# Merging batch 4's projection, spreading the bias row by a matmul, and reordering the queues in an eight-batch FFN kernel

## The diff under test

Batch 4 joins the batches whose matrix W + coeff x sign is formed first. The bias is loaded as one row of 2 KB through GpSimd's queue instead of a broadcast of 256 KB through SyncE's, spread over the partitions by one float32 matmul with a row of ones, and copied to SBUF by ScalarE. Nine matmuls on zeros run instead of twelve. The order of calls changes on every engine; behind the parts shown it changes in the same manner, in small steps (neighbouring calls exchanged).

```diff
-M_TYPE = (5, 6, 7)
-LESS_C = (5, 6, 7)
+M_TYPE = (4, 5, 6, 7)
+LESS_C = (4, 5, 6, 7)
...
+        bias_row = at("bias_row", [1, D], o_u)
+        ones = at("ones", [1, P], o_u + 2048)
...
 # SyncE
-            def load_bias():
-                sp.dma_start(bias[:, :], b_d.partition_broadcast(P)).then_inc(s_bias_in, 16)
...
             load_x(0)
-            load_x(1)
             load_w(2)
             load_w(3)
+            load_x(1)
             load_coeff()
             load_mask(0)
-            load_bias()
+            load_mask(1)
             load_x(2)
+            load_gate(0)
             load_x(3)
-            load_gate(0)
-            load_mask(1)
+            load_mask(4)
             load_mask(2)
+            load_mask(3)
+            load_gate(1)
             load_x(4)
-            load_gate(1)
-            load_mask(3)
-            load_x(5)
-            load_mask(4)
             load_gate(2)
             load_mask(5)
-            load_mask(6)
-            load_gate(3)
+            load_x(5)
+            load_x(7)
             load_x(6)
             load_gate(4)
+            load_gate(3)
+            load_mask(6)
             load_mask(7)
...
 # GpSimd
+            def load_bias():
+                nc.gpsimd.dma_start(bias_row[:, :], b_d.unsqueeze(0)).then_inc(s_bias_in, 16)
+            def make_ones():
+                nc.gpsimd.memset(ones[:, :], 1.0).then_inc(s_ones, 1)
...
             clear_zeros()
+            make_ones()
+            load_bias()
             make_ident()
             split_w(2)
             make_sign(0, 1)
+            make_sign(1, 1)
             gate_lo(0)
-            make_sign(1, 1)
             make_sign(2, 1)
             make_sign(3, 1)
             gate_lo(1)
-            make_sign(4, 1)
...
 # ScalarE
+            def take_bias():
+                a.wait_ge(s_spread, 1)
+                nc.scalar.copy(bias[:, :], q[1][:, :]).then_inc(s_bias, 1)
...
             split_x(0)
-            split_x(1)
             split_w(0)
             split_w(1)
             split_w(2)
             split_w(3)
+            take_bias()
+            split_x(1)
+            less_c(4, 0)
+            less_c(4, 1)
+            split_x(2)
+            gate_hi(0)
+            split_x(3)
+            m_high(4, 0)
             less_c(5, 0)
-            less_c(5, 1)
-            split_x(2)
-            split_x(3)
-            gate_hi(0)
+            m_high(4, 1)
             split_hT(0)
...
 # VectorE (add_bias and evacuate_h wait for s_bias in place of s_bias_in)
             split_x(0)
-            split_x(1)
             split_w(0)
             split_w(1)
+            split_w(3)
+            split_x(1)
             scale_coeff()
-            split_w(3)
+            add_bias(0)
             make_sign(0, 0)
+            make_sign(1, 0)
+            add_bias(1)
             split_x(2)
-            add_bias(0)
-            make_sign(1, 0)
             add_sign(0)
-            add_bias(1)
+            split_x(3)
+            make_m(4, 0)
+            make_m(4, 1)
+            m_low(4, 0)
             make_sign(2, 0)
-            split_x(3)
+            add_sign(1)
             add_bias(2)
-            add_sign(1)
+            make_sign(3, 0)
+            m_low(4, 1)
...
 # TensorE
+            def spread_bias():
+                pe.wait_ge(s_ones, 1)
+                pe.wait_ge(s_bias_in, 16)
+                nc.tensor.matmul(q[1][:, :], ones[:, :], bias_row[:, :], start=True, stop=True).then_inc(s_spread, 1)
...
-            warm_up(12)
+            warm_up(9)
+            spread_bias()
             project_w(0)
             project_w(1)
             project_sign(0)
-            project_w(2)
             project_sign(1)
             transpose_h(0)
+            project_w(2)
             project_w(3)
             transpose_h(1)
             project_sign(2)
             project_sign(3)
             transpose_h(2)
-            project_w(4)
+            p1_early(1)
+            p1_early(0)
             transpose_h(3)
-            project_sign(4)
-            p1_early(0)
-            p1_early(1)
+            project(4)
             p1_late(0)
             p1_late(1)
             p1(2)
+            transpose_h(4)
             p2(0)
-            transpose_h(4)
             project(5)
...
             p1(7)
+            project(7)
             p2(6)
-            project(7)
+            transpose_h(7)
             p1(8)
-            transpose_h(7)
...
```

More of the change, by code:

```diff
@@ L166, in build @@
         s_stored = sem("s_stored")
+        s_bias, s_ones, s_spread = sem("s_bias"), sem("s_ones"), sem("s_spread")
         s_zeros, s_zero, s_ident, s_warm = (sem(n) for n in ("s_zeros", "s_zero", "s_ident", "s_warm"))
@@ L271, in _ @@
             load_gate(6)
-            load_x(7)
             load_gate(7)
@@ L278, in _ @@
             load_raw(2)
-            load_down()
             load_raw(3)
             load_raw(4)
+            load_down()
             load_raw(5)
@@ L381, in _ @@
             gate_lo(1)
-            make_sign(4, 1)
             s3(0)
             s1(0)
+            s1(1)
             s2(0)
-            s1(1)
             s4(0)
@@ L389, in _ @@
             s2(1)
+            s2(2)
+            s3(1)
             s4(1)
-            s3(1)
+            s4(2)
             s3(2)
-            s2(2)
-            s4(2)
             s1(3)
@@ L397, in _ @@
             s4(3)
+            s1(4)
             s3(3)
-            s1(4)
             s2(4)
+            s4(4)
             s3(4)
-            s4(4)
             s1(5)
+            s2(5)
             s3(5)
-            s2(5)
+            s1(6)
+            s2(6)
             s4(5)
             s3(6)
-            s1(6)
-            s2(6)
             s4(6)
+            ds(0)
+            s3(7)
             s1(7)
-            s3(7)
             s2(7)
-            ds(0)
+            s4(7)
+            s3(8)
             s1(8)
-            s4(7)
             s2(8)
-            s3(8)
             s4(8)
+            s3(9)
+            s1(9)
             ds(1)
-            ds(2)
-            s1(9)
-            s3(9)
             s2(9)
-            s1(10)
             s4(9)
             s3(10)
+            s1(10)
             s2(10)
             s4(10)
+            ds(2)
             ds(3)
@@ L609, in _ @@
             split_w(3)
+            take_bias()
[6 more added lines that the diff above has]
+            m_high(4, 0)
             less_c(5, 0)
-            less_c(5, 1)
-            split_x(2)
-            split_x(3)
-            gate_hi(0)
+            m_high(4, 1)
             split_hT(0)
-            split_x(4)
             split_hT(1)
             gate_hi(1)
+            less_c(5, 1)
+            split_x(4)
+            gate_hi(2)
+            split_hT(2)
+            split_hT(3)
             split_x(5)
-            split_hT(2)
-            gate_hi(2)
-            split_hT(3)
             m_high(5, 0)
+            split_x(6)
             less_c(6, 0)
+            keep_p1(0)
             less_c(6, 1)
-            keep_p1(0)
-            m_high(6, 0)
             m_high(5, 1)
@@ L630, in _ @@
             gate_hi(3)
-            split_x(6)
-            take_hT(4)
+            m_high(6, 0)
             keep_p1(2)
             m_high(6, 1)
+            take_hT(4)
             silu_a(0)
+            silu_a(1)
             less_c(7, 0)
             gate_hi(4)
+            t_high(4)
             less_c(7, 1)
-            t_high(4)
+            keep_p1(3)
+            gate_hi(5)
             m_high(7, 0)
[L641 to L644, removed]
+            split_x(7)
             keep_p1(4)
-            split_x(7)
+            gate_hi(6)
+            take_hT(5)
+            keep_p1(5)
             silu_a(2)
-            gate_hi(6)
-            keep_p1(5)
-            take_hT(5)
             silu_a(3)
@@ L653, in _ @@
             t_high(5)
+            m_high(7, 1)
+            take_hT(6)
             keep_p1(6)
             silu_a(4)
-            take_hT(6)
+            silu_a(5)
+            gate_hi(8)
+            t_high(6)
             keep_p1(7)
-            gate_hi(8)
-            silu_a(5)
+            silu_a(6)
             gate_hi(9)
-            t_high(6)
+            keep_p1(8)
+            take_hT(7)
+            gate_hi(10)
             weights_hi(0)
[L663 to L666, removed]
             keep_p1(9)
             t_high(7)
+            keep_p1(10)
             silu_a(7)
             seed(0)
-            keep_p1(10)
             silu_a(8)
+            silu_a(9)
             take_u2(0)
-            silu_a(9)
-            weights_hi(1)
-            take_u4(0)
             silu_a(10)
             seed(1)
+            take_u4(0)
+            weights_hi(1)
             weights_hi(2)
@@ L682, in _ @@
             seed(2)
+            take_u4(1)
             af0_hi(0)
-            take_u4(1)
             take_u2(2)
+            gate_b(1)
             weights_hi(3)
-            gate_b(1)
+            seed(3)
             take_u4(2)
-            seed(3)
```

(210 more changed lines are left out.)

## What the kernel has to compute

```python
# x (8,128,512), mask (8,512,512) of int32, W (512,512), b (512,), coeff (8,)
# W_gate, W_up (1376,512), W_down (512,1376), all float32
sign = 2 * mask - 1
h = einsum('bsi,oi->bso', x, W) + b + einsum('bsi,bio->bso', x, sign) * coeff[:, None, None]
y = (silu(h @ W_gate.T) * (h @ W_up.T)) @ W_down.T
return x + y
```

## Baseline

| what | value |
|---|---|
| median of three runs | 206.7 us |
| the profiled execution's own time | 206.37 us |
| its span | 204.6 us |
| TensorE matmul busy | 198.9 us, 97%, 888 matmuls |
| TensorE weight loads | 162.8 us, 80% |
| VectorE busy | 158.7 us, 78% |
| ScalarE busy | 116.4 us, 57% |
| GpSimd busy | 64.4 us, 31% |
| granted TensorE clock | 1.00 |
| VectorE busy, 10 to 15 / 15 to 20 / 20 to 25 us | 1.74 / 4.09 / 3.79 us of 5 |
| VectorE busy, 30 to 35 / 35 to 40 / 40 to 45 us | 5.00 / 5.00 / 4.93 us of 5 |
| ScalarE busy, 15 to 20 / 20 to 25 / 35 to 40 us | 0.31 / 3.24 / 4.57 us of 5 |
| DMA rate, 10 to 25 / 35 to 40 us | 404 to 406 / 84 GB/s |

### Profiler output for the unedited kernel

The page is one execution under the profiler, slowest core; times in us unless marked ns, Lnnn a source line. Parts: engine busy times, 40 slices in busy tenths (PEclk is TensorE's granted clock), DMA queues, the critical chain, the costliest instruction groups (busy, mean ns, idle before and its releaser), DMA issues.

```text
span 204.6 us, 2518 instructions
## 1 busy us (share of the span) xinstructions
PE 198.9 (97%) x888; PEld 162.8 (80%) x888; DVE 158.7 (78%) x172; ACT 116.4 (57%) x154; POOL 64.4 (31%) x64
## 2 busy tenths in 40 slices
PE   7899999999999999999999999999999999999994
PEld 5488889888888888888878886888887888888882
DVE  0637799999997725858498699689899978979631
ACT  4570639998787767364756543558357376436000
POOL 2225330004002092845949899620600000000000
PEclk9999999999999999999999999999999999999999
DMA  6899978256341397303223002200000000011232
GB/s 203 304 406 404 404 279 303 84 187 205 103 154 51 116 388 267 104 0 118 91 103 95 9 10 95 106 0 0 2 0 0 3 0 0 0 54 51 103 128 77
DMA packets 8940, 25.59 MB, mean 125 GB/s; under 512 B 1120, under 2 KB 1376, under 8 KB 8800
## 3 DMA queue, kind: packets, MB, share of 16 engines
q1 hardware_dynamic: 8496, 24.78, 33.4%
q10 hardware_dynamic: 432, 0.66, 1.0%
HBM read 23.33 MB, written 2.10 MB: 124 GB/s over the span
## 4 chain that ended last, share of the span: by engine, by line
PE 88%; DVE 4%; DMA 3%; issue 1%; ACT 1%; SPq 1%; DVEq 0%; ACTq 0%
PE q L1134 72%; DMA w<-w_dram 3%; PE q L1149 2%; PE q L1162 2%; PE q L1163 2%; PE q L1143 2%; PE q L1146 2%; DVE w_lo L857 2%; PE q L1192 2%; DVE act L882 2%; PE q L1176 1%; PE q L1177 1%; PE q L1181 1%; SPq L202 0%; DVEq L25 0%
## 5 line engine op out<-in xcount | busy, mean ns | idle before, releaser
L1134 PE MATMUL q<-ft_hi,w_hi 128*128 128x512 f32 x110 | 34.0, 391 | 0.5 <-ACT q L512 0.5
L1134 PE MATMUL q<-ft_lo,w_hi 128*128 128x512 f32 x110 | 33.9, 389 | 0.0
L1134 PE MATMUL q<-ft_hi,w_lo 128*128 128x512 f32 x110 | 33.9, 389 | 0.0
L1134 PEld LDWEIGHTS q<-ft_hi,w_hi 128*128 128x128 f32 x110 | 20.5, 188 | 5.4 <-issue 0.9
L1134 PEld LDWEIGHTS q<-ft_hi,w_lo 128*128 128x128 f32 x110 | 20.6, 188 | 4.3
L857 DVE TENSOR_TENSOR w_lo<-s_raw,w_hi 128x1280 fp32r<-128x1280 f32 x11 | 19.9, 1809 | 5.4 <-ACT w_hi L521 5.4
L1134 PEld LDWEIGHTS q<-ft_lo,w_hi 128*128 128x128 f32 x110 | 20.6, 188 | 4.3
L338 POOL TENSOR_TENSOR s_raw<-s_raw 128x256 f32<-128x256 f32 x11 | 10.4, 946 | 33.7 <-DMA s_raw<-gate_up_dram 33.7
L521 ACT CAST w_hi<-s_raw 128x1280 fp32r<-128x1280 f32 x11 | 14.0, 1269 | 10.1 <-PE q L1134 8.6
L1134 PE MATMUL q<-af_lo,df_hi 128*128 128x512 f32 x70 | 19.5, 390 | 0.0
L1134 PE MATMUL q<-af_hi,df_hi 128*128 128x512 f32 x70 | 19.4, 389 | 0.0
(11 more groups left out here) (119 smaller groups left out, 405.4 us busy)
## 6 DMA issues: line engine op xcount, KB each, us to landing
mask<-mask_dram SPq DMA_DIRECT2D x16, 512.0 KB, 8.1
s_raw<-gate_up_dram SPq DMA_DIRECT2D x11, 512.0 KB, 3.2
g_raw<-gate_up_dram SPq DMA_DIRECT2D x11, 256.0 KB, 5.2
d_raw<-down_dram SPq DMA_DIRECT2D x1, 2816.0 KB, 10.8
xT<-xT_dram SPq DMA_DIRECT2D x8, 256.0 KB, 7.2
yT_dram<-y SPq DMA_DIRECT2D x7, 256.0 KB, 2.0
w<-w_dram ACTq DMA_DIRECT2D x2, 256.0 KB, 4.2
w<-w_dram SPq DMA_DIRECT2D x2, 256.0 KB, 5.9
```

What stands on the lines that cost most here:

```text
L1134: return nc.tensor.matmul(out, stationary, moving, start=start, stop=True, skip_group_check=True)
```

## Expected

The prediction took TensorE, busy for 198.9 of 204.6 us, to bound the kernel. It summed 206.7 - 1.8 (removed products) - 0.4 (start) + 0.6 (new waits) = 205.1 us, range 204.1 to 206.6 us.

## On the chip

Run time went up by 1.0%.

| | before | after |
|---|---|---|
| median of 14 runs | 206.57 us | 209.06 us (207.32 to 211.58) |
| the profiled execution, its span | 206.37, 204.6 us | 211.38, 209.6 us |
| recorded matmuls | 888 | 879 |

The ratio after / before is 1.0101, 95% interval 1.0081 to 1.0121: slower, by about 2 us. The profiled execution of after is one of its longest and belongs to the slow ones (210.5 us and more), which the ratio leaves out; the executions behind the ratio have spans of 205.5 to 207.7 us, and what is read from this profile is an upper size.

The account below looks back on a forecast made before the run.

Parts of the forecast that it names:

- Step 1: TensorE at batch 4: 12 projection products in place of 12 plus 8 save 1.8 us, if nothing new makes TensorE wait.
- Step 2: Mask loads or the crowded 30 to 60 us: mask 3 up to 1.3 us later, 0.6 us of new TensorE waits.
- step 3: TensorE's start: the float32 bias product replaces three warm-up products before the first weights are ready, counted as nothing.
- Step 4: Start: w loaded before the second x and split before the scaling gains up to 0.9 us, counted as 0.4 us.
- The way to the other side: Mask loads and VectorE, full from 30 to 45 us, stall TensorE some 3 us: 207.4 us; slower had chance 0.09.

## Afterwards

### Why the prediction was wrong

**What was forecast.** 205.1 us, faster, from 1.8 us of removed products, 0.4 us at the start and 0.6 us of new waits. It became 209.06 us, ratio 1.0101.

**Main cause.** The first 40 us of the kernel had no room for what the change puts there: of its three parts (the merge, the new bias path, the new orders of calls) each made the kernel some 3 us slower by itself, against the 1.8 us that the merge takes off. With only the new bias path the kernel before took 209.68 us; with only the merge, in the places where its calls were put, 209.73 us; with the new orders and neither of the other two 210.11 us (up to 1.8 us of it a wait for the old bias broadcast, which that order meets earlier); all against 206.6 to 206.7 us. Together they took 209.06 us, so the costs don't add: the parts delay the same stretch. In the full change the blocked queue of loads is what TensorE waits for in the end. With the old bias path put back alone the time stayed at 208.93 us; with the spreading product moved behind the first projection the start ran at full clock, the first sign product came 2.6 us earlier, and the time was 209.93 us, with nothing but loads and signs of masks on the chain of waits from 5 to 28 us. The merge and the new bias path together in the old orders were not run, so how much of the loss in the full change is left without the new orders isn't shown.

**Step 1, "what comes off this stream comes off the end, as long as nothing new makes TensorE wait": the condition failed.** The saving is in the trace: batch 4 runs as 12 products from 32.98 to 35.82 us, and eight fewer are left. But with only the merge, and the DMA rate at 403 to 407 GB/s up to 25 us as before, TensorE was busy for 3.22 and 3.71 of 5 us from 30 to 35 and 35 to 40 us, where it had been busy throughout: it waited for batch 4's matrix and for a copy by ScalarE, both behind a VectorE that was busy without a gap from 26.2 to 38.7 us. The forecast took VectorE's extra work as some 2.5 us net, with one bias step less; that step stays, as the merged product is copied out with the bias added (0.68 us at 38.28 us after the change). The busy total of VectorE rose by 2.0 us with only the merge. So not the amount of work was mis-sized but what it costs where it stands.

**Step 2, the new waits, counted as 0.6 us: the term that was mis-sized.** I asked how many bytes stand ahead of each mask, which gave up to 1.3 us more for mask 3, and not which load blocks the queue. GpSimd's half of sign 3 started at 28.23 us in place of 23.77 us, 4.5 us later. Mask 4 needs mask 1's slot and stands ahead of mask 2, whose slot is free, and of mask 3. SyncE issued no load from 7.4 us until sign 1 was made, at 17.08 us, and the DMA engines moved 115 GB/s between 15 and 20 us where they had moved 404. In the old order masks 2 and 3 went out ahead of mask 4. Part of this is step 3's: sign 1 stands on VectorE behind a sum that waits for the delayed first projection. With the start repaired (spreading product moved) the loads went on from 14.54 us, at 256 GB/s between 15 and 20 us, and the masks were still late. The profiled execution of after then waits 1.74 us for ScalarE at 39 us, behind loads of x that the new order puts behind mask 5, which again waits for its slot, and pays half clock behind it; where a varied kernel waited 0.6 to 1.0 us at this place the clock stayed at 1.00. With masks 2 and 3 ahead of mask 4 (and the old bias path) the rate was 415 and 401 GB/s again, but the forming of batch 4's matrix now met a VectorE that was busy for 5.00 of 5 us from 30 to 35 us, TensorE was busy for 2.87 of 5 us, and the kernel took 209.80 us. An order in which the merge pays was not found, so whether one exists stays open.

**Step 3, "the bias product takes the place of three warm-up products, so I count it as nothing": wrong by about 3 us where it acts alone** (209.68 us with only the new bias path). It assumed that the row is there in time and that the product is like a warm-up. The row landed 5.7 us after its issue and TensorE was idle for 2.21 us. The product took 1.56 us, as long as four warm-ups. And the next 13 products started 0.43 us apart in place of 0.23 us, 12 intervals and so some 2.4 us. In sum, 2.0 us for the first product and 2.4 us for the pace, less 0.5 us that the weights had cost before, the first sign product came 3.9 us later. The wait for the row and the pace behind it are separate: with the row first on SyncE's queue the wait went and the half clock stayed (209.09 us).

The Trainium skill, in "DMA: Bandwidth & Descriptors", section Latency and other measured facts, gives a first byte after some 1 us for GpSimd's queue, and 2 us of HBM access at high load. The 5.7 us here are longer than both together, with the DMA engines moving 318 GB/s while TensorE waited.

**Step 4, 0.4 us gained at the start: not seen.** With the new orders and the old bias path TensorE waited 0.79 us for the second weight tile, which landed later than the first gained, and the sign products started at 13.38 us, where they started at 13.15 us before.

**The way to the other side was named.** Mask loads and VectorE stalling TensorE for some 3 us was the stated rival, at 207.4 us (206.7 - 1.8 - 0.4 + 3 gives 207.5), with 0.09 for slower. That both stall TensorE is what was measured, but they cost more than its 3 us, and it left out the bias path. The chance was far too small, given a DMA queue at its limit and a VectorE full from 30 to 45 us.

### What to carry to other kernels

When loads are reordered, walk the issuing queue call by call and ask of each load what frees its buffer and when: one blocked load holds all free ones behind it, and bytes alone don't show it. Where work is merged to spare the busiest engine, ask how long the merged form keeps its input's buffer, and whether the helper engine has room in that very stretch. A one-off product ahead of the stream is not free because the engine "waits anyway": its operand must be there, and it must keep the clock up.

### What the runs showed of the hardware that was not expected

- A float32 product of one row by 512 columns, recorded as two, held TensorE for 1.41 to 2.0 us as the first thing behind the warm-up products and for 1.05 us in the full-rate stream.
- Behind it the projection ran at half rate, granted clock 0.50 from 8.78 to 14.49 us. In front of it TensorE had been idle for 2.2 us; but with the row in time no idle time is recorded there, and the rate was halved all the same (starts 0.42 to 0.43 us apart from 8.08 to 13.2 us), so the idle time alone is not the reason. Behind a full projection the same product did no such harm, and there too only nine warm-up products ran, so nine in place of twelve aren't the reason alone either. The Trainium skill, "TensorE: Matmul & The Clock Gate", Part 1, says that the throttled state is the default and that activity releases it, with 426.7 ns for 512 columns at 1.2 GHz; the 0.43 us agree.
- In the run with the row in time the granted clock of the profile reads 1.00 over the very products that start 0.43 us apart. The starts are the better witness. Its stretches:

```profile
5.48:7.48 2.00, 2.00 (x3) 1.00 0.89 267
7.48:13.20 5.72, 5.72 (x15) 1.00 0.86 343
```

- A wait of TensorE of 2.02 us was followed by products 0.43 us apart (old bias path put back, from 25.47 us), a longer one of 2.46 us was not (spreading product moved, from 26.56 us, 0.23 us apart). The length of the wait alone doesn't decide it.
- Executions of the kernel after scatter from 207.3 to 211.6 us, against 206.2 to 206.9 us for the one before. With only the merge they stay within 209.5 to 209.8 us, with only the new orders or only the new bias path they don't (208.7 to 211.3 us). Why is not shown.
